# Values of attention in pairs of steps, and the causal mask of the transposed scores moved from TensorE to GpSimd

## What was changed

The values of two steps of a chunk are made one after the other (a last odd step alone), once three (local) or four (causal) more score tiles have been put into TensorE's order. The probabilities lie in six slots of 256 columns instead of two of 512, and ScalarE's first exponential of a step waits for the values that last read its slots. In the causal loops the mask matmul on the transposed scores is gone: ScalarE takes the exponential of unmasked scores, and GpSimd then puts zeros in the 128 x 128 triangle of the four heads at once. The values wait for that. GpSimd's other work in the loops is dealt out between the masks. The masks of the local loops and of the row maxima stay on TensorE.

```diff
+SLOTS, SLOT = 6, 256
...
+        self.joined = []
+        for c in range(CPB):
+            first, n = len(self.joined), sum(s[0] == c for s in self.steps)
+            ends = [k + 1 for k in range(0, n - 2, 2)] + [n - 1]
+            self.joined += [first + min(e for e in ends if e >= k) for k in range(n)]
+        self.lag = LOCAL_LAG if local else CAUSAL_LAG
...
+    order, waiting = [], []
+    places, holder, slot = [], [None] * SLOTS, 0
+    for i, (g, k) in enumerate(steps):
+        for m in range(len(g.plan.tiles[k])):
+            while waiting and waiting[0][1] <= 0:
+                order.append((waiting.pop(0)[0], None))
+            for w in waiting:
+                w[1] -= 1
+            order.append((i, m))
+        if k == g.plan.joined[k]:
+            first = g.plan.joined.index(k)
+            waiting += [[i - k + j, g.plan.lag] for j in range(first, k + 1)]
...
-        PR = sb("probs", [P, 2 * G, CH])
+        PR = sb("probs", [P, G, SLOTS * SLOT])
...
+            masks = mask is not None and g.plan.local
...
-                                      stop=mask is None, skip_group_check=True)
-            if mask is not None:
+                                      stop=not masks, skip_group_check=True)
+            if masks:
...
-            A_RING.wait_drained(pe, f"score{g.n}.{k}")
-            half = i % 2 * G
-            at = q0 - c * CH
+            if masked[i] > (masked[i - 1] if i else 0):
+                pe.wait_ge(s_masked, masked[i])
+            else:
+                A_RING.wait_drained(pe, f"score{g.n}.{k}")
+            own, at = places[i][0], q0 - c * CH
             for j in range(G):
                 mm = nc.tensor.matmul(pv[j * VW:j * VW + HD + 1, at:at + nq], VALL[:, g.heads.start + j, kb, :],
-                                      PR[:, half + j, 0:nq], start=new, stop=last, skip_group_check=True)
+                                      PR[:, j, own:own + nq], start=new, stop=last, skip_group_check=True)
...
+            for i, m in order:
+                g, k = steps[i]
+                if m is None:
                     pe_values(pe, i, evacuated)
                     evacuated += g.plan.steps[k][5]
+                    continue
...
+                if m == 0 and free:
+                    act.wait_ge(s_pv, free)
+                bank = A_RING.take(act, f"score{g.n}.{k}")
+                nc.scalar.activation(PR[:, heads[0]:heads[0] + len(heads), own:own + nq],
...
+            def masks():
+                for i, m in order:
+                    g, k = steps[i]
+                    if m != len(g.plan.tiles[k]) - 1 or masked[i] == (masked[i - 1] if i else 0):
+                        continue
+                    yield 0
+                    A_RING.wait_drained(pool, f"score{g.n}.{k}")
+                    own = places[i][0]
+                    keep(PR[:, :, own:own + P], [[0, G], [1, P]], 0, -1, 0.0).then_inc(s_masked, 1)
...
             def after_f(n, b):
                 at = tiles_of(b)
+                yield f"m{n}{b} root"
                 root(f"m{n}{b}", nscale[:, at], spread[:, at])
-                D_RING.wait_drained(pool, f"f{n}{b} proj")
+                yield 1
+                pool.wait_ge(s_norm, NORMS[f"m{n}{b}"] * TPB)
                 g_.tensor_tensor(X[:, at, :], X[:, at, :], Z[:, at, :], ALU.add).then_inc(s_xz, 1)
...
+            in_order(norm_and_z(0, 0))
+            in_turn(POOL_TURNS, masks(), side())
...
+LOCAL_LAG, CAUSAL_LAG = 3, 4
```

More of the change, by code:

```diff
@@ L89, with __init__ @@
     pass
[L92 to L103, removed]
+class Turns:
+    def __init__(self):
+        self.filled = 0
         self.names = []
@@ L108, in __init__, with turn, mark, need @@
         self.made = set()
+    def turn(self, name):
+        self.filled += 1
+        self.names.append(name)
+        self.turns.append("core")
+    def mark(self, name):
+        self.marks[name] = self.filled
+    def need(self, name):
+        self.due.append((self.filled, name))
+class Ring(Turns):
+    def __init__(self, banks, full, empty):
+        super().__init__()
+        self.banks, self.full, self.empty = banks, full, empty
+        self.taken = 0
+        self.at = {}
     def fill(self, pe, name, turn="side"):
@@ L133, in wait_filled @@
         eng.wait_ge(self.full, self.at[name][n])
[L135 to L139, removed]
 def in_turn(ring, core, side):
@@ L213, in schedule @@
     events.sort(key=lambda e: e[:2])
-    return groups, steps, events
+    order, waiting = [], []
[10 more added lines that the diff above has]
+            waiting += [[i - k + j, g.plan.lag] for j in range(first, k + 1)]
+        n = -(-g.plan.steps[k][3] // SLOT)
+        slot = (-(-slot // n) * n) % SLOTS
+        free = max([holder[j] for j in range(slot, slot + n) if holder[j] is not None], default=-1) + 1
+        places.append((slot * SLOT, free))
+        holder[slot:slot + n] = [i] * n
+        slot += n
+    order += [(i, None) for i, _ in waiting]
+    return groups, steps, events, order, places
 SOON_AT, BOUND_AT, LATE_AT, LAST_AT, TURN_AT = 0.08, 0.55, 0.1, 0.17, 0.05
@@ L275, in program @@
         caus_n = sb("causal_n", [P, P], BF16)
-        caus_t = sb("causal_t", [P, P], BF16)
         loc_n = sb("local_n", [P, 2 * P], BF16)
@@ L364, in program @@
         s_rows = [sem(f"neg_max_rows{i}_stored") for i in range(2)]
-        s_pv, s_evac = sem("pv_step"), sem("pv_read")
+        s_pv, s_evac, s_masked = sem("pv_step"), sem("pv_read"), sem("probs_masked")
+        POOL_TURNS = Turns()
         s_parts, s_stored = sem("parts"), [sem(f"parts{c}_stored") for c in range(CPB)]
@@ L380, in program @@
         N_A, N_F, N_B = 15, 7, 4
-        groups, steps, events = schedule()
+        groups, steps, events, order, places = schedule()
+        masked = []
+        for g, k in steps:
+            masked.append((masked[-1] if masked else 0) + (not g.plan.local and g.plan.steps[k][6] is not None))
         def by_head(w):
@@ L482, in pe_score_tile @@
                                       QA[g.par][:, c, j, q0 - c * CH:q0 - c * CH + nq], start=u == 0,
-                                      stop=mask is None, skip_group_check=True)
-            if mask is not None:
+                                      stop=not masks, skip_group_check=True)
+            if masks:
                 part = bank[:, 0:len(heads) * nq].rearrange("p (h q) -> p h q", h=len(heads))
                 mm = nc.tensor.matmul(part[:, :, 0:mask[1]], idb[:, :],
-                                      mask_t[:, None, mask[0]:mask[0] + mask[1]].broadcast_to([P, len(heads), mask[1]]),
+                                      loc_t[:, None, mask[0]:mask[0] + mask[1]].broadcast_to([P, len(heads), mask[1]]),
                                       start=False, stop=True, skip_group_check=True)
             mm.then_inc(A_RING.full, 1)
+            if mask is not None and not g.plan.local and m == len(g.plan.tiles[k]) - 1:
+                POOL_TURNS.turn(f"mask{g.n}.{k}")
         def pe_values(pe, i, evacuated):
@@ L519, in pe_turn, with pe_norm @@
                 yield gap
+        def pe_norm(name):
+            yield 5
+            if name:
+                D_RING.need(f"{name} variance")
+                POOL_TURNS.mark(f"{name} root")
+            yield 2.5
+            if name:
+                D_RING.mark(f"{name} root")
+            yield 3
         def pe_rows(pe, w, name, src, b, n):
@@ L691, in pe_after_a @@
             pe_rows(pe, a_ow[:, :], f"a{b} out", f"a{b} ot", b, P)
-            yield 11
+            yield from pe_norm(f"f0{b}")
             yield from pe_before_loop(pe, 0, b)
@@ L702, in pe_after_f @@
             pe_rows(pe, f_o[:, :], f"{tag} proj", f"{tag} ot", b, P)
-            yield 11
+            yield from pe_norm(f"m{n}{b}")
             yield from pe_turn(pe, N, f"m{n}{b}", f"{tag} ht2", b, 1)
@@ L731, in pe_after_f @@
             mm.then_inc(D_RING.full, 1)
-            yield 11
+            yield from pe_norm(None if n else f"b{b}")
         def pe_channel(pe, b):
@@ L763, in pe_channel @@
             mm.then_inc(D_RING.full, 1)
-            yield 4
+            POOL_TURNS.mark(f"nroot{b}")
+            yield 3
+            D_RING.mark(f"nroot{b}")
+            yield 2
             D_RING.need(f"dm{b}")
@@ L804, in pe_channel @@
             pe_rows(pe, ch.MM, f"b{b} out", f"b{b} ht", b, P)
-            yield 14
+            yield 3
+            yield from pe_norm(f"f1{b}")
         def pe_middle(pe, b, evacuated):
@@ L844, in _ @@
             pe.wait_ge(s_ones, 2 * 2 * G * 16)
[L845 to L870, removed]
@@ L871, in _ @@
+            into = 0
+            for i, m in order:
+                g, k = steps[i]
+                if m is None:
                     pe_values(pe, i, evacuated)
                     evacuated += g.plan.steps[k][5]
+                    continue
+                step = g.plan.steps[k]
+                into = 0 if (k, m) == (0, 0) else into + 1
```

(72 more changed lines are left out.)

1 line of the change is left out of this document (removed).

## What the kernel has to compute

```python
x = x + attn_a(layernorm(x))          # local attention, a latent branch and a gate
x = x + ffn(layernorm(x))             # ffn(x): x += attn(rmsnorm(x)); x += moe(rmsnorm(x))
x = x + attn_b(layernorm(x))          # attention over channels, 16 heads of 64
x = x + ffn(layernorm(x))
# attn in ffn, per batch and head:
a = einsum('bhqd,bhkd->bhqk', q, k) * hd ** -0.5
a = softmax(where(triu(ones((s, s)), 1), -1e9, a), axis=-1)
out = einsum('bhqk,bhkd->bhqd', a, v)
```

## Where the time went without the edit

| | |
|---|---|
| median of 3 runs | 1046.81 us (1040.57 to 1051.46) |
| profiled execution | 1047.53 us, span 1045.8 us |
| TensorE busy | 903.3 us (86%), mean granted clock 0.96 |
| VectorE, ScalarE, GpSimd busy | 679.1, 505.7, 103.4 us (65, 48, 10%) |
| chain that ended last | TensorE 51%, VectorE 24%, issue 16%, transfers 4% |
| idle of TensorE's weight load before the values (L505) | 43.4 us until issue, 21.4 us until an exponential |

### One profiled run, no edit

One profiled execution on the slowest core, in us unless ns is written; L12 is line 12 of the kernel. 1 busy time (PEld: TensorE's weight loads), 2 busy tenths in 40 slices (PEclk: granted clock), 3 DMA queues, 4 the chain that ended last, 5 costly groups with the idle time before them and its releaser, 6 DMA issues.

```text
span 1045.8 us, 16941 instructions
## 1 busy us (share of the span) xinstructions
PE 903.3 (86%) x6769; PEld 461.5 (44%) x6769; DVE 679.1 (65%) x1201; ACT 505.7 (48%) x936; POOL 103.4 (10%) x116
## 2 busy tenths in 40 slices
PE   4699899897878999988898988888989888899957
PEld 2255565454434434434444334344443353533334
DVE  8474655866887766775656757756567577477243
ACT  3234254454444766545345663544456544366721
POOL 6011400030003000010010300100103001000010
PEclk9888789999999999999999999999999999999988
DMA  4514131123111131100000041100000410000000
GB/s 110 124 32 128 39 113 47 47 63 111 47 24 42 29 105 47 35 14 24 24 23 25 1 130 31 36 1 24 24 24 19 131 24 24 24 24 25 21 1 21
DMA packets 54750, 47.96 MB, mean 46 GB/s; under 512 B 7624, under 2 KB 54416, under 8 KB 54544
## 3 DMA queue, kind: packets, MB, share of 16 engines
q1 hardware_dynamic: 52816, 46.33, 16.4%
q10 hardware_dynamic: 1856, 0.55, 0.3%
HBM read 32.81 MB, written 13.63 MB: 44 GB/s over the span
## 4 chain that ended last, share of the span: by engine, by line
PE 51%; DVE 24%; issue 16%; DMA 4%; SPq 2%; ACT 2%; POOL 1%; POOLq 0%; DVEq 0%
DVE neg_max L1109 12%; PE pv_bank L505 10%; PE max_bank L454 9%; PE score_bank L481 8%; PE max_bank L461 3%; DMA k_rows<-qk_parts 3%; PE score_bank L486 3%; PE max_bank L527 2%; PE max_bank L712 2%; PE max_bank L728 2%; PE max_bank L667 2%; SPq L1466 2%; DVE stats L1122 2%; PE score_bank L535 1%; DVE normed L1134 1%
## 5 line engine op out<-in xcount | busy, mean ns | idle before, releaser
L895 ACT ACTIVATE probs<-score_bank 128x512 f32<-128x512 f32 (+1 forms) x728 | 398.3, 581 | 399.3 <-PE score_bank L486 291.6
L1109 DVE TENSOR_REDUCE neg_max<-max_bank 128x4 f32<-128x1024 f32 (+7 forms) x416 | 424.8, 1045 | 209.1 <-PE max_bank L461 207.5
L454 PE MATMUL max_bank<-k_rows,q_rows 126*128 126x256 bf16 (+3 forms) x1024 | 225.4, 318 | 76.0 <-DVE neg_max L1109 47.2
L481 PE MATMUL score_bank<-q_rows,k_rows 128*128 128x512 bf16 (+3 forms) x1056 | 261.0, 314 | 2.1 <-ACT probs L895 0.7
L505 PE MATMUL pv_bank<-probs,v_all 128*9 128x512 f32 (+3 forms) x2112 | 206.4, 463 | 0.8 <-ACT probs L895 0.5
L481 PEld LDWEIGHTS score_bank<-q_rows,k_rows 128*128 128x128 bf16 x1056 | 89.8, 99 | 164.2 <-ACT probs L895 66.0
L454 PEld LDWEIGHTS max_bank<-k_rows,q_rows 126*128 126x128 bf16 x1024 | 83.3, 100 | 170.0 <-DVE neg_max L1109 76.0
L1528 POOL TENSOR_TENSOR nscale<-spread,neg_half 128x8 f32<-128x8 f32 x12 | 19.8, 1650 | 727.5 <-DVE spread L1317 404.7
L461 PE MATMUL max_bank<-causal_n,ident_b 128*128 128x128 bf16 (+1 forms) x448 | 87.0, 229 | 0.0
L486 PE MATMUL score_bank<-causal_t,ident_b 128*128 128x128 bf16 (+2 forms) x352 | 86.0, 244 | 0.0
L461 PEld LDWEIGHTS max_bank<-causal_n,ident_b 128*128 128x128 bf16 x448 | 43.2, 98 | 44.2 <-issue 2.2
(11 more groups left out here) (213 smaller groups left out, 793.9 us busy)
## 6 DMA issues: line engine op xcount, KB each, us to landing
q_rows<-qk_parts SPq DMA_DIRECT2D x144, 96.0 KB
k_rows<-qk_parts SPq DMA_DIRECT2D x144, 96.0 KB
qk_parts<-qk_split SPq DMA_DIRECT2D x24, 384.0 KB, 3.6
qk_parts<-qk_split SPq DMA_DIRECT2D x12, 256.0 KB, 3.9
b_qkv_w<-L_attn_b_w_qkv SPq DMA_DIRECT2D x1, 1536.0 KB, 6.6
x<-L_attn_a_x SPq DMA_DIRECT2D x2, 512.0 KB, 5.7
out<-x SPq DMA_DIRECT2D x2, 512.0 KB, 3.2
q_rows<-neg_max_rows SPq DMA_DIRECT2D x48, 8.0 KB
```

Source lines behind the costliest of these rows:

```text
L454: mm = nc.tensor.matmul(bank[:, at + k:at + k + w], QA[g.par][0:TOP, qb // HQ, j, qb % HQ * P:(qb % HQ + 1) * P], KA[g.par][0:TOP, j, k0 + ...
L481: mm = nc.tensor.matmul(bank[:, at:at + nq], KA[g.par][:, j, kb * P:(kb + 1) * P], QA[g.par][:, c, j, q0 - c * CH:q0 - c * CH + nq], start ...
L895: nc.scalar.activation(PR[:, half + heads[0]:half + heads[0] + nh, 0:nq], bank[:, 0:nh * nq].rearrange("p (h q) -> p h q", h=nh), ACT.Exp, ...
L1109: v.tensor_reduce(nmax[:, heads[0]:heads[0] + nh, qb], src[:, :, 0:nk], AX.X, ALU.max, negate=True).then_inc(D_RING.empty, 1)
```

## On the chip

The kernel now needs 0.61% less time.

The changed kernel takes 1043.65 us (median of 20 runs, 1035.35 to 1051.45), the kernel before 1048.78 us beside it (1040.57 to 1055.66): ratio 0.9939, 95% interval 0.9917 to 0.996. It is 0.6% faster, where 1015 us, 3% less, was forecast, and it lies outside the range.

The account below looks back on a forecast made before the run. TensorE was taken to set the pace in the causal loops. Masks (28 us) and turns (up to 26) leave it, 54 together; 0.7 counts, 6 us is given back: 1047 - 38 + 6 = 1015 us, range 994 to 1036.

Parts of the forecast that it names:

- Work leaves TensorE: Causal loops: mask matmuls on transposed scores (28 us) and turns to the values (up to 26 us) leave TensorE, 54 us together.
- the turns: TensorE's switches from scores to values and back, about 0.22 us each; pairing takes them from 264 to 136, up to 26 us.
- 0.7 of it reaches the end: Of the 54 us saved on TensorE, 0.7 is counted as shortening the kernel, 38 us.
- the chain that ended last: The profile's chain, about a third VectorE, transfers and others; the reason for counting 0.7 of TensorE's saving.
- GpSimd gives back 6 us, with the bursts: Loss of 6 us for GpSimd additions (2.35 us) ahead of selects and bursts of values leaving VectorE's banks dry.
- the lag of four tiles: Four score tiles, about 2.5 us, before the causal values; selects done within it, with ScalarE's exponential, stay off the path.
- The strong rival: Causal values wait for exponential plus select, stalling TensorE 1.5 us 64 times: 96 us lost, 1089 us; slower by over 1%: 0.06.
- bursts of values: Two steps' values back to back on TensorE (2 us) leave VectorE's two banks dry; part of the 6 us given back.

## Looking back

### Why the prediction was wrong

The groups of four heads are counted from 0: 0 to 7 are local, 8 to 23 causal. "Half clock" is time in which the granted clock was 1.2 and not 2.4 GHz. Traces are of one execution each, and that of the changed kernel is 8 us longer than its median.

**The main cause.** The work did leave TensorE, but nearly all of the time came back in two forms: idle time of TensorE (125.3 us before, 154.7 in the changed kernel's trace) and half clock (83.7 us before, 122.9 after). The sharpest place is the wait for the keys' transfer ahead of the last attention's two batch rows, in groups 15 and 19. It was 2.9 and 3.2 us at a full clock, and is 4.2 and 4.7 us with 6.8 us of half clock at each; the two groups grew from 43.2 and 43.4 us to 49.5 and 50.0. When that one wait was put later in TensorE's order (at 0.65 instead of 0.55 of the group's columns) the changed kernel went from ratio 0.9939 to 0.9848, about 10 us less, and both groups lost 6 us. The same edit in the kernel before gave 0.9982 (0.9959 to 1.0005), at most 4 us. So most of these 10 us are a loss that the change brought on itself.

**Why that wait grew.** It was not because TensorE came sooner. Counted from the first projection of those keys, TensorE reached the wait after 15.5 us against 15.2 before, and the keys landed after 19.7 us against 18.1. Of this 1.6 us, 1.2 lie on VectorE: its twelve operations on these queries and keys took 8.43 us instead of 7.22, three of them lengthened by 0.3 to 0.4 us beside a GpSimd select. The traces of four kernels bear this out. With the pairs and no selects the twelve took 7.22 us and the waits were 3.2 and 3.4 us; with the selects and no pairs 8.36 us, waits of 4.1 and 3.9; with both 8.43, waits of 4.2 and 4.7; with every select made twice 9.55 and 9.33, waits of 4.9 and 5.2. No run kept the selects away from these operations, so how much of the whole time this is worth was not measured.

**Work leaves TensorE: right, over-sized.** The sum said 28 us for the masks and 26 for the turns, 54 in all, or 28/16 + 6 x 0.2 = 2.95 us in each causal group. In groups 10 and 11, where no side work stands (32.35 us each before), the masks' removal without pairs gave 2.25 us, the pairs alone 1.4 (0.23 for each of six turns), both together 2.55. Each half was as large as counted or larger, but the two do not add up; 2.55 us in sixteen groups is 41.

**"0.7 of it reaches the end": this is the step that failed.** The forecast took 38 of its 54 us as gain, by the shares of the chain that ended last, gave back 6, and the kernel gained 5 us. The factor has it that a third of each group's saving is lost, evenly. The loss was not even. Groups 10 and 11 kept their 2.55 us, seven of the causal groups together gained 18.9 us, and the nine others grew from 469.8 to 490.9 us.

**The clock was left out of the sum.** TensorE was busy in 73.3 of the 83.7 us of half clock before and in 103.7 of 122.9 after; half of the 30.4 us more, 15 us, was lost. Its busy time fell by 25.7 us (903.3 to 877.6), so its work, counted at full clock, fell by about 41. The trace then adds up: -41 us of work, +29 of idle time and +15 for the clock give +3, against spans of 1045.8 and 1049.6. In the usual execution the loss by the clock was smaller: the median clock of the 20 was 0.947, against 0.956 and 0.958 in two sets of executions of the kernel before. That makes, as an estimate, some 20 us more of half clock instead of 39, and a total of -4 or -5, near the measured -5.

The Trainium skill, TensorE: Matmul & The Clock Gate, section "HAM oscillation — how this bites in real kernels", describes this: waits for transfers between short bursts of matmuls let the clock be halved, and the penalty is the time in that state times one half. The trace agrees in the mechanism and the size. A pair of values behind the 4.2 us wait took 3.10 us instead of 1.83. With 16 matmuls put into that wait the clock stayed at 1.00 and group 15 was 2.8 us shorter, and half of the 6.8 us is 3.4, or 2.8 without the 1.2 us of it in which TensorE still waited.

**GpSimd gives back 6 us, with the bursts: right where it looked, but it looked at one wait only.** The forecast named the lag of four tiles as what keeps the selects off the path. TensorE's matmuls waited for a select 2.5 us in all, in 3 places. With every select made twice the kernel took 1058.96 us (1.0089), 16 us more, and there these waits were 10.5 us in all. What the forecast had no term for is the VectorE operation that a select lengthens, and what waits for it. The strong rival (1.5 us of stall at each of 64 waits, 1089 us) did not come about. Nor did bursts of values drain the kernel by themselves: the pairs alone, without selects, ran at 0.9941. But the selects alone ran at 0.99, so in the two together the pairs added nothing.

**What stays open.** With the wait moved, the changed kernel gains 16 us by its ratio in place of the forecast 32, and still has 154 us of idle time against 125 before. Part of that stands in groups 12, 16 and 20, with side work (projections and small layers) between their tiles, where it was 7.8 to 9.2 us before and 10.6 to 12.0 now. When more score tiles were put between the side work's steps it fell to 4.6 to 6.0 us there and came back one and three groups later, in a kernel at 0.988. Whether these groups lose by shorter tiles, by the lengthened VectorE operations, or by the side work that the change also dealt out anew (it begins at least one score tile later, with slightly changed pauses) was not tried. Nor was what pairs do to the local groups (285.1 us before, 286.9 with pairs alone, 289.1 with both, while two traces of the same local code differ by 5 us).

### What to carry to other kernels

In a kernel whose order is fixed ahead, work taken off the busiest engine pays in full only where no wait on something slower stands. Split the saving by stretch, look at the longest wait that the engine has in each, and count from the start of what it waits for: does the engine arrive sooner, or does the other side come later? Work moved to an idle engine can slow a third one. After such a change, retune the places of the waits before judging it: one number was worth more here than the change itself. An idle time of TensorE that grows by a microsecond or two can also cost the clock, so count the granted clock of each stretch beside its busy time.

### What the runs showed of the hardware

- In the kernel before, waits of 2.9 and 3.2 us at one place of the order left the clock at 1.00 over the group. With pairs alone, waits of 3.2 and 3.4 us at that place came with 3.4 us at 1.2 GHz each, and in the changed kernel waits of 4.2 and 4.7 us with 6.8 us each. Sixteen matmuls of no use in that wait (3.62 us) kept the clock full.
- A GpSimd select on 128 x 512 f32 in SBUF and some VectorE operations on SBUF lengthened each other: a VectorE operation of 0.68 us took 1.12 us, one of 0.43 us took 0.74, and the select took up to 1.18 us, with a median of 0.63. VectorE's reductions from PSUM took as long beside a select as without one (1.22 us for 1024 columns).
- A GpSimd select in place on four heads of 128 f32 columns, with a stride between the heads, took 0.66 us in the mean, as much as one on 512 columns in a row (0.67 us).
- Values of two steps of 512 queries back to back took 1.83 us, two single ones 0.98 us each. So of the 0.23 us that a joined turn saves (1.4 us in a group with six of them), some 0.13 us is in the matmuls' own time here, and the rest ahead of them.
